# A fused cross-attention and expert kernel: order of the work in its head, and when the experts' weights are split

### What does this kernel compute?

```python
def reference(x, ctx, mask, g_xattn, g_ffn, Wq, bq, Wk, bk, Wv, bv, Wo, bo, gamma, beta, rs, router_w, gate_w, up_w, down_w):
    # cross-attention on the layer norm of x
    hs = layernorm(x)                       # mean and variance over 256
    q, k, v = heads(hs @ Wq.T + bq), heads(ctx @ Wk.T + bk), heads(ctx @ Wv.T + bv)
    scores = clip(q @ k.T / sqrt(16), -50, 50)
    scores = clip(where(mask > 0.5, scores, -10000.0), -50.0, 50.0)
    probs = softmax(scores); probs = probs / (probs.sum(-1) + 1e-8)
    delta = clip(rs, 0, 0.3) * (merge(probs @ v) @ Wo.T + bo)
    x = x + tanh(g_xattn) * (layernorm(delta) * gamma + beta)
    # one expert per token, weighted
    h = layernorm(x); logits = h @ router_w.T
    expert, weight = argmax(logits), softmax(top_2(logits))[0]
    out = (silu(h @ gate_w[expert].T) * (h @ up_w[expert].T)) @ down_w[expert].T
    return x + tanh(g_ffn) * weight * out
```

### What does the change do?

In the head, ScalarE normalises (x times `rstd` plus `nmr`, minus mean times `rstd`, which Pool makes by two more products per block). TensorE transposes two blocks ahead and no longer between the halves of a projection. Pool splits key and value weights, after the inverse roots and before `stage_q(0)`. The 14 loads behind one semaphore become four semaphores: the query bias, key and value weights, masks, and the eight small ones, which move from ScalarE's queue to SyncE's behind chunk 0. x blocks 3 and 4 are issued ahead of wk and wv. The clearing of the context sums in PSUM goes from eight matmuls to one memset of VectorE. The gates and the spread of the value bias move from the head into batch 0.

For the experts' weights, SyncE loads chunk 3 first and then one group i (gate and up piece i and down piece i) at a time: group 0 ahead of batch 1's loads, groups 1 to 7 one per chunk from there. Pool splits one piece before batch 2 and one in each of batches 2 to 16, behind `stage_q`.

```diff
-NPARAM = 8 + 3 + NKT
+NPARAM = 2 + 3 + 3
...
         @block.sync
             load_x(2)
-            for dst, src in ((w_raw2, wk), (w_raw3, wv)):
-                sp.dma_start(dst[:], src).then_inc(params_loaded, 16)
             load_x(3)
             load_x(4)
+            for dst, src in ((w_raw2, wk), (w_raw3, wv)):
+                sp.dma_start(dst[:], src).then_inc(kv_loaded, 16)
             for t in range(NKT):
-                sp.dma_start(mask_i[0:KEYS[t], t, :], mask_t[KOFF[t]:KOFF[t] + KEYS[t], :]).then_inc(params_loaded, 16)
+                sp.dma_start(mask_i[0:KEYS[t], t, :], mask_t[KOFF[t]:KOFF[t] + KEYS[t], :]).then_inc(mask_loaded, 16)
...
             load_chunk(0, 0)
+            for dst, src in ((bk_sb, bk), (rw_sb, router)):
+                sp.dma_start(dst[:], src).then_inc(params_loaded, 16)
+            for dst, src in ((bo_sb, bo), (gam, gamma), (bet, beta)):
+                sp.dma_start(dst[:], src.partition_broadcast(P)).then_inc(params_loaded, 16)
+            for k, src in enumerate((g_xattn, g_ffn, rs)):
+                sp.dma_start(scal[:, k:k + 1], src.partition_broadcast(P)).then_inc(params_loaded, 16)
...
-            for c in range(1, CPB - 1):
+            for c in range(1, CPB):
                 sp.wait_ge(at_lo, c)
                 load_chunk(0, c)
             sp.wait_ge(q_stored, KC * NBLK)
             sp.wait_ge(w_split, 4)
             sp.wait_ge(mask_ready, NKT)
             sp.wait_ge(w_cleared, 1)
-            for k in range(NGU):
-                load_part(k, sources(k)[0])
-            sp.wait_ge(at_lo, CPB - 1)
-            load_chunk(0, CPB - 1)
-            later = [(k, part) for k in range(NGU, SPLITS) for part in sources(k)]
+            def load_group(i):
+                for k in (i, NGU + i):
+                    for lo, hi, at, n, src in sources(k):
+                        sp.dma_start(piece(k)[1][lo:hi, at:at + n].bitcast(F32), src).then_inc(w_loaded[i], 16)
+            load_group(0)
             def batch_loads(b):
                 zero_rows(b)
                 for c in range(CPB):
                     sp.wait_ge(at_lo, b * CPB + c)
                     load_chunk(b, c)
-                    if isinstance(b, int) and b == 1:
-                        for k, part in later[c::CPB]:
-                            load_part(k, part)
+                    i = (b - 1) * CPB + c + 1 if isinstance(b, int) else NGU
+                    if i < NGU:
+                        load_group(i)
...
         @block.gpsimd
+                pool.wait_ge(x_rstd, k + 1)
+                nc.gpsimd.tensor_tensor(mur[:, tiles], mv_in[:, tiles, 0], rstd[:, tiles], ALU.mult).then_inc(x_mur, 1)
+                pool.wait_ge(x_mur, k + 1)
+                nc.gpsimd.tensor_scalar(nmr[:, tiles], mur[:, tiles], -1.0, None, ALU.mult).then_inc(x_nmr, 1)
+            def split_key_value_weights():
+                pool.wait_ge(kv_loaded, 32)
...
+            split_key_value_weights()
...
+            pieces = [k for i in range(NGU) for k in (i, NGU + i)]
+            def split_piece(n):
+                i, (hi, lo) = n // 2, piece(pieces[n])
+                pool.wait_ge(w_loaded[i], 16 * NPART[i])
+                nc.gpsimd.tensor_copy(hi, lo.bitcast(F32)).then_inc(w_hi, 1)
+                pool.wait_ge(w_hi, n + 1)
+                nc.gpsimd.tensor_tensor(lo, lo.bitcast(F32), hi.bitcast(F32), ALU.subtract).then_inc(w_lo, 1)
...
-            split_weights(range(0, SPLITS // 2))
             stage_q(2)
             pool.wait_ge(gates_applied, 3)
             add_beta(0)
             add_beta(B - 1)
-            split_weights(range(SPLITS // 2, SPLITS))
-            with pool.Fori(2, B - 1) as b:
+            split_piece(0)
+            for b in range(2, SPLITS + 1):
+                follow(b - 2)
+                stage_q(b + 1)
+                split_piece(b - 1)
+                scatter(b - 2)
+                add_beta(b - 1)
+            with pool.Fori(SPLITS + 1, B - 1) as b:
...
         @block.vector
+                    if p is None:
+                        if u == 2:
+                            apply_gates()
+                        if u == 5:
+                            spread_value_bias()
...
             x_moments(0)
             x_moments(1)
-            norm_x(0)
             split_query_weights()
+            place_query_bias()
             normed_lo(0)
-            norm_x(1)
             x_moments(2)
+            normed_lo(1)
+            x_moments(3)
+            normed_lo(2)
+            x_moments(4)
+            normed_lo(3)
+            split_first(0)
+            make_masks()
+            normed_lo(4)
+            split_first(1)
+            dve.wait_ge(hst_lo, KC * NBLK)
+            dve.memset(ps[:, 2:4, :], 0.0).then_inc(ctx_cleared, 1)
             dve.wait_ge(params_loaded, 16 * NPARAM)
-            place_query_bias()
-            split_key_value_weights()
-            x_moments(3)
-            norm_x(2)
-            normed_lo(1)
-            make_masks()
-            apply_gates()
-            x_moments(4)
-            norm_x(3)
-            normed_lo(2)
-            norm_x(4)
-            split_first(0)
-            normed_lo(3)
-            split_first(1)
-            normed_lo(4)
-            dve.wait_ge(q_stored, KC * NBLK)
             place_q(0)
             keys_first(0, 0)
             keys_second(0, 0)
             value_pair(0, 0)
-            spread_value_bias()
...
         @block.scalar
+            def norm_x(k):
+                ac.wait_ge(x_nmr, k + 1)
+                if k >= 2:
+                    ac.wait_ge(hs_transposed, k - 1)
+                for j in range(BT):
+                    n = k * BT + j
+                    ac.activation(hs[:, k % 2, j, :], x_all[:, n, :], ACT.Identity, bias=nmr[:, n:n + 1],
+                                  scale=rstd[:, n:n + 1]).then_inc(hs_ready, 1)
...
-                    if m == 0 and k + 1 < NBLK:
-                        normed_hi(k + 1)
+            norm_x(0)
             normed_hi(0)
-            ac.wait_ge(params_loaded, 16 * NPARAM)
-            for k in range(2):
-                ac.activation(tg[:, k:k + 1], scal[:, k:k + 1], ACT.Tanh).then_inc(gates_ready, 1)
+            norm_x(1)
+            normed_hi(1)
+            norm_x(2)
             ac.wait_ge(bq_ready, 2)
             for k in range(NBLK):
                 store_queries(k)
+                if k + 2 < NBLK:
+                    normed_hi(k + 2)
+                if k + 3 < NBLK:
+                    norm_x(k + 3)
+                if k == 2:
+                    ac.wait_ge(params_loaded, 16 * NPARAM)
+                    for n in range(2):
+                        ac.activation(tg[:, n:n + 1], scal[:, n:n + 1], ACT.Tanh).then_inc(gates_ready, 1)
...
         @block.tensor
-                    if m == 0 and k + 1 < NBLK:
-                        transpose_normed(k + 1)
             transpose_normed(0)
+            transpose_normed(1)
             pe.wait_ge(wq_split, 2)
             for k in range(NBLK):
                 project_queries(k)
+                if k + 2 < NBLK:
+                    transpose_normed(k + 2)
             pe.wait_ge(w_split, 4)
             pe.wait_ge(pads_set, 2)
-            for half in range(2):
-                for part in range(2):
-                    pe.matmul(ps[:, 2 + half, part * D:(part + 1) * D], zeros[:, 0:P], zeros[:, 0:D], start=True,
-                              stop=True).then_inc(ctx_cleared, 1)
...
             pe.wait_ge(pads_set, 4)
+            pe.wait_ge(ctx_cleared, 1)
             pe.wait_ge(q_stored, KC * NBLK)
```

More of the change, by code:

```diff
@@ L185, in build @@
         rstd = sb(first, "rstd", [P, NT])
+        mur = sb(first, "mur", [P, NT])
+        nmr = sb(first, "nmr", [P, NT])
         w_raw = sb(first, "w_raw", [P, KC, D])
@@ L233, in build @@
         x_rstd = sem("x_rstd")
+        x_mur = sem("x_mur")
+        x_nmr = sem("x_nmr")
         eps_set = sem("eps_set")
@@ L275, in build @@
         wo_loaded = sem("wo_loaded")
-        up_loaded = sem("up_loaded")
-        down_loaded = sem("down_loaded")
+        w_loaded = [sem(f"w_loaded{i}") for i in range(NGU)]
+        kv_loaded = sem("kv_loaded")
+        mask_loaded = sem("mask_loaded")
+        bq_loaded = sem("bq_loaded")
         w_cleared = sem("w_cleared")
@@ L398, in sources @@
             return found
-        NDOWN = sum(len(sources(k)) for k in range(NGU, SPLITS))
+        NPART = [sum(len(sources(k)) for k in (i, NGU + i)) for i in range(NGU)]
         def last_one(p):
@@ L464, in _ @@
             sp.wait_ge(w_cleared, 1)
-            def load_part(k, part):
-                lo, hi, at, n, src = part
-                sp.dma_start(piece(k)[1][lo:hi, at:at + n].bitcast(F32), src
-                             ).then_inc(down_loaded if k >= NGU else up_loaded, 16)
-            for k in range(NGU):
-                load_part(k, sources(k)[0])
-            sp.wait_ge(at_lo, CPB - 1)
-            load_chunk(0, CPB - 1)
```

(42 more changed lines are left out.)

12 lines of the change are left out of this document (4 added, 8 removed).

### Where does the old version spend its time?

The page is one execution under the profiler, slowest core; times in us unless marked ns, Lnnn a source line. Parts: engine busy times, 40 slices in busy tenths (PEclk is TensorE's granted clock), DMA queues, the critical chain, the costliest instruction groups (busy, mean ns, idle before and its releaser), DMA issues.

```text
span 1408.6 us, 64856 instructions
## 1 busy us (share of the span) xinstructions
PE 1343.6 (95%) x26488; PEld 1219.0 (87%) x26488; DVE 1163.6 (83%) x2401; ACT 957.4 (68%) x1046; POOL 435.4 (31%) x552
## 2 busy tenths in 40 slices
PE   4889999999999999999999999999999999998597
PEld 4878999999999999999999999999999999997496
DVE  7577888888888888888888888888888888887575
ACT  2466777777777777777777777777777777775364
POOL 3386233232222222232322212222323232121165
PEclk9999999999999999999999999999999999999598
DMA  6332222222221222222222221222222222210142
GB/s 187 113 98 85 69 77 78 65 78 78 68 78 52 63 77 77 68 78 78 65 78 76 70 76 46 72 75 78 68 78 73 69 78 68 78 51 6 45 119 60
DMA packets 72607, 105.44 MB, mean 75 GB/s; under 512 B 7462, under 2 KB 52881, under 8 KB 72562
## 3 DMA queue, kind: packets, MB, share of 16 engines
q1 hardware_dynamic: 67682, 97.79, 23.1%
q0 software_dynamic: 3584, 6.62, 1.5%
q10 hardware_dynamic: 1296, 0.41, 0.1%
HBM read 64.10 MB, written 41.60 MB: 75 GB/s over the span
## 4 chain that ended last, share of the span: by engine, by line
PE 91%; DVE 4%; DMA 2%; SPq 1%; ACT 1%; issue 1%; POOL 1%; POOLq 0%; ACTq 0%; DVEq 0%
PE ps L1286 45%; PE ps L1359 22%; PE ps L1380 19%; PE ps L1406 2%; DVE ex L809 1%; PE ps L1395 1%; PE ps L1501 1%; DMA at_raw<-ctx_t 1%; ACT ex L1188 1%; DMA mask_i<-mask_t 1%; PE ps L1518 1%; DVE hst_p L709 0%; PE ps L1389 0%; SPq L425 0%; PE ps L1401 0%
## 5 line engine op out<-in xcount | busy, mean ns | idle before, releaser
L1188 ACT ACTIVATE ex<-ps,m_bias,m_scale 120x1600 f32<-120x1600 f32 (+1 forms) x384 | 648.1, 1688 | 167.2 <-PE ps L1359 164.7
L809 DVE TENSOR_SCALAR ex<-ex 120x1600 f32<-120x1600 f32 (+1 forms) x384 | 387.6, 1010 | 108.5 <-ACT ex L1188 108.5
L1359 PE MATMUL ps<-qbd,kt_p 32*120 32x200 f32 (+1 forms) x9216 | 340.5, 278 | 6.0 <-ACT ex L1188 5.4
L1359 PEld LDWEIGHTS ps<-qbd,kt_p 32*120 32x120 f32 (+1 forms) x9216 | 274.0, 179 | 76.1 <-ACT ex L1188 35.1
L1286 PE MATMUL ps<-wv_p,at_p 128*120 128x256 f32 (+1 forms) x2304 | 324.6, 291 | 4.9 <-DVE kt_p L770 4.7
L1286 PEld LDWEIGHTS ps<-wv_p,at_p 128*120 128x120 f32 (+1 forms) x2304 | 286.8, 184 | 22.8 <-DVE kt_p L770 9.3
L1286 PE MATMUL ps<-at_p,wk_p 128*128 128x362 f32 x1536 | 304.4, 340 | 0.0
L1286 PEld LDWEIGHTS ps<-at_p,wk_p 128*128 128x128 f32 x1536 | 249.5, 189 | 13.1
L623 POOL DMA_INDIRECT rec_d<-rec,slot_u x32 | 45.7, 1428 | 673.9 <-DVE slot_u L940 622.4
L1380 PE MATMUL ps<-ex,v_pair 120*17 120x100 f32 x8192 | 199.7, 249 | 0.0
L1380 PEld LDWEIGHTS ps<-ex,v_pair 120*17 120x17 f32 x8192 | 180.0, 98 | 0.6 <-issue 0.4
(11 more groups left out here) (166 smaller groups left out, 1288.3 us busy)
## 6 DMA issues: line engine op xcount, KB each, us to landing
at_raw<-ctx_t SPq DMA_DIRECT2D x128, 361.0 KB, 3.0
rec_d<-zeros SPq DMA_DIRECT2D x32, 1040.0 KB, 5.8
recs<-rec_d SPq DMA_DIRECT2D x32, 130.0 KB, 2.1
x_all<-x SPq DMA_DIRECT2D x5, 640.0 KB, 11.5
x_in<-x SPq DMA_DIRECT2D x32, 100.0 KB
w_gu<-w_ffn SPq DMA_DIRECT2D x8, 352.0 KB, 5.5
rec_d<-rec,slot_u POOLq DMA_INDIRECT x32, 2.9
out<-y_out,dest POOLq DMA_INDIRECT x32, 2.5
```

The costliest lines, as they stand in the source:

```text
L809: dve.tensor_scalar(e, e, EXP_LO, EXP_HI, ALU.max, ALU.min).then_inc(clipped, 1)
L1188: ac.activation(ex[0:n, u % NE], sps[0:n], ACT.Exp, bias=column(m_bias, n, t, g), scale=column(m_scale, n, t, g)).then_inc(exped, 1)
L1359: last = pe.matmul(sps[0:n, i, m * HR * S:(m + 1) * HR * S], kt_p[rows, x_, c % 2, m, o:o + n], qbd[rows, y, m].rearrange("p h s -> p (h s ...
```

### What were the times without the change?

| | us |
|---|---|
| median of 3 runs | 1411.67 (1411.05 to 1412.75) |
| profiled execution | 1410.82 |
| its span, first to last instruction | 1408.6 |
| head, up to the first score matmul | 57.10 |
| batch 0, first scores to first scores | 46.17 |
| batch 1 | 41.56 |
| batch 3, as the ones after it | 38.50 |

### What was predicted before the run?

TensorE, busy for 95% of the span, was taken as the bound. Head -9.1, batch 0 -8.5, batch 1 -4.0 and batches 2 to 16 +1.5 sum to -20.1 us, giving 1391.5 us, range 1387 to 1402.

### Did it help?

Faster: a run takes 1.5% less time than it did.

The changed kernel takes 1390.08 us (median of 4 runs, 1389.52 to 1391.76), the kernel before 1411.36 us beside it: a ratio of 0.9853, 95% interval 0.9836 to 0.987. The forecast was 1391.5 us.

The account below looks back on a forecast made before the run.

Parts of the forecast that it names:

- The bound and the stages: Whole kernel: TensorE works 38.46 of 38.50 us in a settled batch, so gains lie in head, batch 0 and batch 1.
- Head, -9.1: Before the first scores: TensorE and ScalarE pace the head, first scores at 47.9 to 48.0 instead of 57.1 us.
- VectorE is through masks, lo parts, chunk 1 at about 40: End of head: VectorE, PSUM memset included, finishes about 40 us, covered by some 2 us before keys start at 42.9.
- Batch 0, -8.5: Batch 0: the wait for chunk 3's load and the cold clock go; 46.17 becomes 37.5 and 0.2 us.
- chunk 3 is now loaded before any experts' weights: Batch 0's load order: chunk 3 no longer queues behind eight weight loads; part of the -8.5 us there.
- rival C: Batch 0: the stall only moves to chunk 4, behind zeros and group 0; 1396 us, chance 0.07.
- Batch 1, -4.0: Batch 1: Pool splits just one piece, so VectorE is no longer late; 41.56 becomes 37.5 us.
- Batches 2 to 16, +1.5: Fifteen pieces split in full batches cost 0.1 us each through the port Pool and VectorE share; range 0 to +8.
- The clip waits for Pool's cast: Batches 2 to 16: VectorE's clip waits for Pool's cast, the key part is 0.35 to 0.45 us late, 0.1 lost.
- A: Batches 2 to 16: clip behind Pool's subtract stalls TensorE; 1428 us, chance 0.05; half strength 1400.5, another 0.12.
- B: Head gains only 5 to 7 us, ScalarE slower or Pool late with queries; 1394 to 1396 us, chance 0.2.
- D: Batch 0: chunk 3's load was not what TensorE waited for; about 1398 us, chance 0.02.

Follow-up runs that it names:

- e3_chunk3_first: The kernel before with one edit: chunk 3 of batch 0 is loaded ahead of the eight experts' weight loads; 1405.04 us, ratio 0.997.
- e7_split_behind_clip8: The changed kernel with Pool waiting for the eighth clip of the batch before each piece of batches 2 to 16; 1392.22 us, ratio 0.9869.

### Why was the prediction right, step by step?

**The bound and the stages.** Right. TensorE paces every settled batch, so each stage could be worked out by itself. The halves add only to within a few microseconds, though, and that the whole agrees to 0.3 us (-20.4 of span against -20.1) is in part luck: batches 2 to 16 cost 1.1 more than forecast, batch 31 and the tail came out 0.9 shorter by their spread, and the head of before varies by 1.4.

**Head, -9.1; measured -8.8.** The frame was right: ScalarE at 2.57 us a block, first scores at 48.32 against 47.9 to 48.0. Inside, two errors nearly cancel, which is luck. Projections 1 to 3 started up to 0.7 us ahead of my list, and projection 3 ended 1.0 ahead (I had taken 4.0 us for 24 matmuls; the next work starts 3.6 behind their start). And the step "VectorE is through masks, lo parts, chunk 1 at about 40" was 2.4 us short; the memset of PSUM ended at 42.38. The masks took 1.3 us in the kernel before, and 4.2 beside Pool here: the last low part ended at 39.86, where projection 4 was to start at 38.9, and TensorE waited 2.00 us. I had counted Pool's delay by VectorE there (3.9, up to 6), but not VectorE's by Pool, though the earlier trace rows show one. Where two engines hold each other up, both directions have to be priced.

**Batch 0, -8.5; measured -9.0.** Right in mechanism: chunk 3's load stood behind eight others. What the prediction gave as the cure, "chunk 3 is now loaded before any experts' weights", saves 5.2 us by the median when it stands alone (`e3_chunk3_first`); without groups the stall moved by one chunk in the execution that was profiled. The prediction had this as rival C, and in the changed kernel, where a group is 0.6 MB, it didn't come.

**Batch 1, -4.0; measured -4.2.** Right.

**Batches 2 to 16, +1.5; measured +2.6.** The term was mis-sized, and its mechanism was right for half of it. "The clip waits for Pool's cast" is seen at 251.98 and costs 0.15 us for a gate and up piece, 1.0 in seven batches, and nothing for a down piece, where the clip takes 1.04 us. The other 0.1 in every one of the fifteen comes from Pool's list being written out, which I had costed at nothing without saying so. A part of a diff that only rewrites a loop moves the phase of everything in it.

**Rivals.** A fell: nowhere in the changed kernel does a clip come behind the subtract with TensorE close behind. Where I forced it (`e7_split_behind_clip8`), 1.06 us of waiting cost TensorE 0.4, not 1.4, since the ninth clip isn't straight ahead of the keys. B fell by size (0.3 us), C by the landings (3.3 us at most), D by `e3_chunk3_first`, where the unit that had waited for chunk 3 took 3.01 us instead of 7.47.

### What carries over to other kernels?

When one engine is at 100% in the steady state, price a change stage by stage, and look at what stands between that engine and the next in line: 0.1 us on a chain without slack is worth more than 1 us beside it. A transfer that someone waits for must not stand behind a row of transfers that nobody waits for, and moving it ahead can hand the stall to the next one; spread the row. Work that is moved to an idle engine can still get in a busy one's way, as Pool did in VectorE's here: put it behind the step that has no slack, by a wait on that step's own semaphore (one line, 2.9 us here). A cause read in one profile holds for that execution: put its time beside those of the others.

### What did the runs show of the hardware that I had not expected?

- Eight Pool memsets in a row without waits (0.53 us each, 3.81 in all) held a VectorE `tensor_scalar` until the last was through: 2.49 us instead of 0.98. A copy and a subtract with a semaphore wait between them let it in (1.20, the subtract then took 2.33). Cutting a long Pool instruction into pieces isn't enough; in another kernel, at the same phase to 0.01 us, it came in at once (1.08).
- Pool's copy of 100x1 took 0.18 us with work right behind it and 0.83 in the loop or ahead of a wait, and the next instruction began 0.14 us behind its start instead of 0.79. `root_x` took 0.55 or 1.33, but the next instruction began 0.5 us behind its start in either case: read such rows by their starts.
- Identical parts of a program vary from execution to execution by amounts as large as the effects looked for: the head of before between 55.7 and 57.1 us, batch 31 with the tail between 145.8 and 147.6. Batches 17 to 29, by contrast, took 38.48 to 38.56 in all fourteen profiles; differences of a tenth could be read only in such batches.
